# The last gathers, the merge, the gates and the sum of four experts: several blocks in a row, or one block in two halves of nodes, with TensorE adding two of every five node blocks

### What does this kernel compute?

```python
e = leaky_relu(a_src[src] + a_dst[dst], 0.2)       # every node is also its own neighbour
ee = exp(e - segment_max(e, dst)[dst])
alpha = ee / (segment_sum(ee, dst)[dst] + 1e-16)
agg = segment_sum(h[src] * alpha, dst) + b_gat     # 4 heads x 4 experts = 16 values of a node
scores = layernorm(agg, ln_gamma, ln_beta).reshape(M, HEADS, NUM_EXPERTS).mean(1)
topk_s, topk_i = top_k(scores, 2)
w = softmax(topk_s)
for ei in range(4):
    g = where(topk_i == ei, w, 0.0).sum(-1)        # the gate of a node for this expert
    out = out + g[..., None] * expert_output[ei]
return x + out
```

### What does the change do?

The separate blocks become one, `Finish`, without barriers between its parts. The 50 gathers are issued without waits between them and signal by halves of 25 node blocks. The outputs have six buffers instead of two (the last one is `g.room`; the experts' weights are freed sooner), all loaded at the start. Merge and gates are worked out for the first half of the nodes, two groups are added, then merge and gates for the second half, then the other eight groups. The products by heads and the comparisons use fewer and wider instructions. In each group VectorE adds three of the five node blocks. For the other two, ScalarE writes the gates onto the diagonals of four 128x128 matrices, TensorE adds `x` (with the identity) and the four outputs in PSUM, and ScalarE copies the sum back to `g.x`.

```diff
-class Combine:
...
+class Finish:
...
+    HALVES = 2
+    PER = NB // HALVES
+    SPACES = 6
+    BYDVE = 3
+
+    def run(self):
...
+        y = [s.sb(f"y{k}", [P, size])[:] for k in range(self.SPACES - 1)] + [g.room[:, 0:size]]
...
+        diag = [s.sb(f"diag{k}", [P, P]) for k in range(2 * EXPERTS)]
+        acc = [s.ps(f"acc{k}") for k in range(2)]
...
+                def load(i):
+                    sp.dma_start(y[i % self.SPACES], outputs[i * EXPERTS * P:(i + 1) * EXPERTS * P, :]
+                                 .rearrange("(q p) w -> p q w", p=P)).then_inc(loaded[i % self.SPACES], 16)
+
+                def store(i):
+                    lo, hi, full = i * SUPER, (i + 1) * SUPER, N // P
+                    if hi <= full:
+                        sp.dma_start(g.out[lo * P:hi * P, :].rearrange("(b p) d -> p b d", p=P),
+                                     g.x[:, lo:hi, :]).then_inc(out_stored, 16)
+                    else:
+                        sp.dma_start(g.out[lo * P:full * P, :].rearrange("(b p) d -> p b d", p=P),
+                                     g.x[:, lo:full, :]).then_inc(out_stored, 16)
+                        sp.dma_start(g.out[full * P:N, :], g.x[0:N - full * P, full, :]).then_inc(out_stored, 16)
+
+                for i in range(self.SPACES):
+                    load(i)
+                for i in range(groups):
+                    sp.wait_ge(used, i + 1)
+                    sp.wait_ge(read, (i + 1) * BYPE_)
+                    if i + self.SPACES < groups:
+                        load(i + self.SPACES)
+                    store(i)
+                sp.wait_ge(out_stored, 16 * (groups + 1))
+
+            @block.gpsimd
+            def _(pool):
+                pool.wait_ge(indexed, 1)
+                for b in range(NB):
+                    pool.indirect_dma_start(rows[:, b, :], None, sums,
+                                            bass.IndirectOffsetOnAxis(ap=ei[:, b:b + 1], axis=0)).then_inc(got[b // PER], 16)
+                for k in range(self.HALVES):
+                    pool.wait_ge(got[k], 16 * PER)
 
             @block.vector
             def _(v):
...
+                def prepare():
+                    ln.link(v.tensor_scalar(e1[:], g.end2[:], -1.0, 0.0, ALU.add, ALU.max))
+                    ln.link(v.tensor_copy(ei[:], e1[:]))
+                    v.sem_inc(indexed, 1)
+                    ln.link(v.tensor_tensor(none[:], g.end2[:], g.start2[:], ALU.is_le))
+                    ln.link(v.tensor_scalar(none[:], none[:], -BIG, None, ALU.mult))
+                    top = own[:, :, A:]
+                    ln.link(v.tensor_tensor(top, top, own[:, :, F:A], ALU.add))
+                    ln.link(v.scalar_tensor_tensor(out=top, in0=top, scalar=0.2, in1=top, op0=ALU.mult, op1=ALU.max))
+                    ln.link(v.memset(own[:, :, F:A], 1.0))
+                    v.wait_ge(par_got, 48)
+                def merge(k):
+                    now = slice(k * PER, (k + 1) * PER)
+                    both = [rows[:, now, :], own[:, now, :]]
+                    for e in range(EXPERTS):
+                        ln.mark(v.memset(worse[:, :, e:e + 1], float(EXPERTS - 1 - e)))
+                    v.wait_ge(got[k], 16 * PER)
+                    ln.link(v.tensor_tensor(both[0][:, :, A:], both[0][:, :, A:], wide(none[:, now], GH), ALU.add))
+                    ln.link(v.tensor_tensor(mt[:], both[0][:, :, A:], both[1][:, :, A:], ALU.max))
+                    for x in both:
+                        ln.mark(v.tensor_tensor(x[:, :, A:], x[:, :, A:], mt[:], ALU.subtract))
+                    ln.settle()
+                    v.sem_inc(shifted, 1)
+                    for n, x in enumerate(both):
+                        v.wait_ge(exped, 2 * k + n + 1)
+                        ln.mark(v.tensor_tensor(heads(x[:, :, 0:F]), heads(x[:, :, 0:F]), every(x[:, :, A:]), ALU.mult))
+                        ln.mark(v.tensor_tensor(x[:, :, F:A], x[:, :, F:A], x[:, :, A:], ALU.mult))
+                    ln.settle()
+                    x = both[0]
+                    ln.link(v.tensor_tensor(x[:, :, 0:A], x[:, :, 0:A], both[1][:, :, 0:A], ALU.add))
+                    ln.link(v.tensor_scalar(mt[:], x[:, :, F:A], 1e-16, None, ALU.add))
+                    ln.link(v.reciprocal(mt[:], mt[:]))
+                    ln.link(v.tensor_tensor(heads(c[:]), heads(x[:, :, 0:F]), every(mt[:]), ALU.mult))
+                def gate(k):
+                    now = slice(k * PER, (k + 1) * PER)
+                    ln.link(v.tensor_tensor(c[:], c[:], tall(par[:, 0, :]), ALU.add))
+                    ln.link(v.tensor_reduce(m[:], c[:], AX.X, ALU.add))
+                    ln.link(v.tensor_scalar(m[:], m[:], 1.0 / F, None, ALU.mult))
+                    ln.link(v.tensor_tensor(c[:], c[:], wide(m[:], F), ALU.subtract))
+                    ln.link(v.tensor_tensor(sq[:], c[:], c[:], ALU.mult))
+                    ln.link(v.tensor_reduce(r[:], sq[:], AX.X, ALU.add))
+                    v.tensor_scalar(r[:], r[:], 1.0 / F, EPS, ALU.mult, ALU.add).then_inc(var_ready, 1)
+                    ln.link(v.tensor_tensor(c[:], c[:], tall(par[:, 1, :]), ALU.mult))
+                    v.wait_ge(rooted, k + 1)
+                    ln.link(v.reciprocal(r[:], r[:]))
+                    ln.link(v.tensor_tensor(c[:], c[:], wide(r[:], F), ALU.mult))
+                    ln.link(v.tensor_tensor(c[:], c[:], tall(par[:, 2, :]), ALU.add))
+                    ln.link(v.tensor_reduce(sc[:], c[:].rearrange("p b (h e) -> p b e h", h=GH), AX.X, ALU.add))
+                    ln.link(v.tensor_scalar(sc[:], sc[:], 1.0 / GH, None, ALU.mult))
+                    ln.link(v.tensor_reduce(m[:], sc[:], AX.X, ALU.max))
+                    v.tensor_tensor(sq[:, :, 0:E_], sc[:], wide(m[:], E_), ALU.subtract).then_inc(scored, 1)
+                    for d in range(1, EXPERTS):
+                        n = EXPERTS - d
+                        ln.link(v.tensor_tensor(cmp_[:, :, 0:n], sc[:, :, 0:n], sc[:, :, d:], ALU.is_ge))
+                        ln.link(v.tensor_tensor(worse[:, :, d:], worse[:, :, d:], cmp_[:, :, 0:n], ALU.add))
+                        ln.link(v.tensor_tensor(worse[:, :, 0:n], worse[:, :, 0:n], cmp_[:, :, 0:n], ALU.subtract))
+                    ln.link(v.tensor_scalar(worse[:], worse[:], 1.5, None, ALU.is_lt))
+                    v.wait_ge(chances, k + 1)
+                    ln.link(v.tensor_tensor(sc[:], sq[:, :, 0:E_], worse[:], ALU.mult))
+                    ln.link(v.tensor_reduce(m[:], sc[:], AX.X, ALU.add))
+                    ln.link(v.reciprocal(m[:], m[:]))
+                    ln.link(v.tensor_tensor(gates[:, now, :], sc[:], wide(m[:], E_), ALU.mult))
+                    v.sem_inc(gated, 1)
+                def add(i):
+                    v.wait_ge(loaded[i % self.SPACES], 16 * (i // self.SPACES + 1))
+                    for q in range(EXPERTS):
+                        for j in range(self.BYDVE):
+                            x = g.x[:, i * SUPER + j, :]
+                            ln.mark(v.scalar_tensor_tensor(out=x, in0=y[i % self.SPACES][:, q, j * D:(j + 1) * D],
+                                                           scalar=gates[:, i * SUPER + j, q:q + 1], in1=x,
+                                                           op0=ALU.mult, op1=ALU.add))
+                        ln.settle()
+                    v.sem_inc(used, 1)
+                prepare()
+                merge(0)
+                gate(0)
+                add(0)
+                add(1)
+                merge(1)
+                gate(1)
+                for i in range(2, groups):
+                    add(i)
+            @block.scalar
+            def _(act):
+                def functions(k):
+                    now = slice(k * PER, (k + 1) * PER)
+                    act.wait_ge(shifted, k + 1)
+                    for x in (rows, own):
+                        act.activation(x[:, now, A:], x[:, now, A:], ACT.Exp).then_inc(exped, 1)
+                    act.wait_ge(var_ready, k + 1)
+                    act.activation(r[:], r[:], ACT.Sqrt).then_inc(rooted, 1)
+                    act.wait_ge(scored, k + 1)
+                    act.activation(sq[:, :, 0:E_], sq[:, :, 0:E_], ACT.Exp).then_inc(chances, 1)
+                def diagonals(n, b):
+                    if n >= 2:
+                        act.wait_ge(summed, n - 1)
+                    for q in range(EXPERTS):
+                        act.activation(diag[n % 2 * EXPERTS + q][:], g.ident[:], ACT.Copy,
+                                       scale=gates[:, b, q:q + 1]).then_inc(spread, 1)
+                def result(n, b):
+                    act.wait_ge(summed, n + 1)
+                    act.activation(g.x[:, b, :], acc[n % 2][:, 0:D], ACT.Copy).then_inc(read, 1)
+                blocks = [i * SUPER + self.BYDVE + j for i in range(groups) for j in range(BYPE_)]
+                early = 2 * BYPE_
+                functions(0)
+                act.wait_ge(gated, 1)
```

(155 more changed lines are left out.)

### What does the profiler show before the change?

How to read it: one execution, slowest core, us unless ns; L and a number is a source line. 1 busy time by engine, 2 the same in 40 slices (tenths; PEclk the granted TensorE clock), 3 DMA queues, 4 the chain that set the end, 5 groups by cost and what they waited for, 6 DMA issues and landing times. The chain is left out here.

```text
span 4598.0 us, 47652 instructions
## 1 busy us (share of the span) xinstructions
PE 2495.6 (54%) x9416; PEld 1798.8 (39%) x9416; DVE 3337.8 (73%) x9750; ACT 1863.2 (41%) x5930; POOL 2830.7 (62%) x2820
## 2 busy tenths in 40 slices
PE   0512212211138995765555555526599999999500
PEld 0311111111126773254444444415467667676300
DVE  8658788887765876688898888867466666666627
ACT  2134444444436341167777777735222222222000
POOL 3567777777731013477777777734477777777640
PEclk9955555555569997855555555556699999999755
DMA  3268888888846501356666666631122222222116
GB/s 98 74 239 313 305 300 301 306 306 315 306 161 262 230 21 48 132 194 221 222 221 221 222 220 220 216 132 20 36 59 60 62 57 65 61 55 61 46 51 238
DMA packets 246026, 767.63 MB, mean 167 GB/s; under 512 B 69075, under 2 KB 133965, under 8 KB 216077
## 3 DMA queue, kind: packets, MB, share of 16 engines
q1 hardware_dynamic: 121228, 518.93, 29.7%
q0 software_dynamic: 115632, 237.42, 18.2%
q10 hardware_dynamic: 8912, 8.79, 0.6%
HBM read 479.47 MB, written 285.46 MB: 166 GB/s over the span
## 5 line engine op out<-in xcount | busy, mean ns | idle before, releaser
L1996 POOL DMA_INDIRECT g1e_kv<-kvtable,g_src x782 | 825.6, 1056 | 242.8 <-issue 236.4
L2308 POOL DMA_INDIRECT x1l_ge<-rtable,x1e_src x832 | 805.3, 968 | 269.4 <-issue 251.7
L1092 POOL DMA_INDIRECT g0e_zg<-ztable,g_src x782 | 791.8, 1012 | 243.5 <-issue 238.0
L2068 ACT ACTIVATE g1e_kv<-g1e_kv 128x32 f32<-128x32 f32 x3128 | 690.5, 317 | 0.0
L2022 PE MATMUL g1e_pe<-g_wedge,g1e_eat 64*128 64x128 f32 x1564 | 414.8, 439 | 450.6 <-DVE g1e_kv L2105 428.7
L2022 PEld LDWEIGHTS g1e_pe<-g_wedge,g1e_eat 64*128 64x128 f32 x1564 | 350.1, 324 | 534.9 <-issue 526.3
L1201 PE MATMUL g0e_pt<-g0e_dg,g0e_xn 128*128 128x128 f32 x200 | 60.0, 455 | 752.1 <-ACT g0e_dg L1230 723.1
L1181 DVE SCALAR_TENSOR_TENSOR g0e_ob<-g0e_ob,g0e_wd,g0e_zg 128x256 f32<-128x256 f32 x782 | 381.7, 488 | 42.5 <-ACT g0e_zg L1261 16.0
L2536 PE MATMUL x1l_py<-x1r_w,l_room 128*128 128x256 f32 x1600 | 388.7, 387 | 27.3 <-DVE x1l_yb L2375 27.3
L1201 PEld LDWEIGHTS g0e_pt<-g0e_dg,g0e_xn 128*128 128x128 f32 x200 | 46.6, 321 | 781.0 <-ACT g0e_dg L1230 750.9
L2536 PEld LDWEIGHTS x1l_py<-x1r_w,l_room 128*128 128x128 f32 x1600 | 305.6, 193 | 113.5 <-DVE x1l_yb L2375 40.5
(11 more groups left out here) (470 smaller groups left out, 5274.3 us busy)
## 6 DMA issues: line engine op xcount, KB each, us to landing
gat_sums<-g0e_ob SPq DMA_DIRECT2D x46, 2193.0 KB, 8.4
g0e_ea<-in_edge_attr SPq DMA_DIRECT2D x46, 2176.0 KB, 14.5
msg_sums<-g1e_ob SPq DMA_DIRECT2D x46, 1156.0 KB, 4.6
qfirst<-f_zero SPq DMA_DIRECT2D x46, 1088.0 KB, 27.4
g1e_qd<-qfirst SPq DMA_DIRECT2D x46, 1088.0 KB, 5.3
expert_outputs<-x1l_yb SPq DMA_DIRECT2D x40, 640.0 KB, 3.0
x1g_y<-expert_outputs SPq DMA_DIRECT2D x10, 2560.0 KB, 9.6
g1e_ea<-in_edge_attr SPq DMA_DIRECT2D x46, 544.0 KB, 6.7
```

The lines of the kernel that those rows point to most:

```text
L1092: pool.indirect_dma_start(zg[h][:, k, :], None, ztable, bass.IndirectOffsetOnAxis(ap=g.src[:, col:col + 1], axis=0)).then_inc(z_got[h], 16)
L1996: pool.indirect_dma_start(kv[t % KV][:, k, 0:2 * MSG], None, kvtable, bass.IndirectOffsetOnAxis(ap=g.src[:, col:col + 1], axis=0)).then_in ...
L2068: ins = act.activation(vv, vv, ACT.Copy, scale=kv[t % KV][:, k, 2 * MSG + a:2 * MSG + a + 1])
L2308: pool.indirect_dma_start(ge[k][:, c, :], None, table, bass.IndirectOffsetOnAxis(ap=src[:, col:col + 1], axis=0)).then_inc(got[k], 16)
```

### What were the times without the change?

| | |
|---|---|
| median of 3 runs | 4600.87 us (4599.87 to 4601.27) |
| profiled execution | 4599.9 us, span 4598.0 us |
| busy over the span | PE 2495.6, PEld 1798.8, DVE 3337.8, ACT 1863.2, POOL 2830.7 us |
| mean granted TensorE clock | 0.702 |
| first of the 50 gathers | issued at 4388.65 us |
| VectorE's additions, 200 | 82.8 us busy, first at 4494.63, start of the last 4588.4 us |
| idle of VectorE before them | 12.4 us, of it 6.2 for loads of the outputs |
| an outputs load, 2560 KB, issue to landing | 8.9 / 9.6 / 10.3 us (min, median, max) |
| window 4400 to 4450 us | POOL 37.82 us busy, all others 0; clock 0.50 |

### Did it help?

Change in run time: -1.7%.

The changed kernel took 4525.34 us (median of four, 4516.11 to 4527.36), the kernel before 4601.07 us on the same chip (4599.87 to 4605.65): a ratio of 0.983, 95% interval 0.9818 to 0.9842, so about 76 us less. It is faster by more than 0.2%; the forecast was 4543 us with 4520 to 4568.

A forecast was written before the change was run, and what follows sets the result against it. It took three serial one-engine stretches (gathers, merge and gates, additions, these also against full DMA) as the bound; overlapped, eight groups end at 4522, plus 10 us slow TensorE and 9 us tail: span near 4541. Predicted 4543 us, 80% range 4520 to 4568.

The forecast's parts named there:

- the mechanism: End of the kernel: gathers, merge with gates, and additions, one after another before, would overlap; span some 57 us shorter.
- two limits: Final sum: VectorE's 200 additions at 0.414 us also run against a full DMA, share 1.00 at 353 GB/s.
- eight groups in about 43 us: Final sum after the second half's gates: eight groups of 12 VectorE additions with their waits, from 4479 to 4522 us.
- 48 us for the six early loads: Loads of expert outputs at the start of the block: 15.7 MB, about 48 us, sharing DMA engines with the gathers.
- The overlap of gathers and merge: First half of the nodes: 25th gather issued at about 4417 us, landing at 4432, merge and gates done at 4450.
- The term for gathers that land late beside the early loads: First half's gathers: issued by about 4417 us, landed at 4432, as six early loads share the DMA engines.
- long there: Second half's gathers, after two groups of 10 to 11 us on VectorE: already landed, so no wait for them.
- Merge and gates of a half: Merge and gates for each half of the nodes: half the data and fewer instructions, 18 us.
- the 10 us added for a slow TensorE: TensorE's blocks in the sum: low clock for some blocks, then the rise; 10 us more, to 4532 us.
- The tail: End of the kernel after the last addition: 9 us, to a span near 4541 us.
- The danger named for the other side: Sum: TensorE stays at 0.50, waiting for ScalarE, 6.6 us a block, 106 us for 16; slower by over 0.2%: 0.03.

### Why was the prediction right, and where its terms were off?

The kernel became 1.7% faster (4601.07 to 4525.34 us) because its last stretch, in which gathers, merge with gates, and the sum had followed one another, became an overlapped one with a shorter sum. From the start of the last scatter to the end it took 216.7 us before and 137.9 after. Undoing parts on the chip splits the 78.8 us. With VectorE alone adding, two buffers, and the merge held back until all gathers had landed, the new block took 199.2 us: 17.5 us come from the single block itself, among them 3.8 because the gathers start sooner and 4.4 because the gates' parameters are loaded ahead. (It was profiled in an execution that was some 90 us longer ahead of the stretch; the stretch itself showed no sign of that.) Letting the first half start early brings it to 169.9 us: 29.3 from the overlap. Six buffers and TensorE's two blocks of five together bring it to 137.9: 32.0 from the faster sum. The shares hold in this order, and each is a difference of two single traces; holding back the merge in the finished kernel costs 22.8 us and not 29.3. There the first merge starts 3.1 us later (39.0 instead of 35.9 us after the scatter, beside six early loads instead of two), and VectorE waits 5.0 us for the second half's gathers anyway, instead of 2.5.

The forecast was 4543 us. It had the mechanism right, and its number was nearer than its terms: counted from the start of the last scatter it had 159.7 us to the end (4541 less 4381.3), and 137.9 were measured, 21.8 less. 5.4 us of that don't show in the whole time, because the work ahead of the scatter happened to take that much longer in the profiled execution. That is luck. Step by step:

- **The sum had two limits, and the change lifts both.** The forecast said that VectorE would go from 20 to 12 additions a group and that early loads would take the transfers off the path, with eight groups in about 43 us. They took 42.7. The forecast's 48 us for the six early loads is a slip, since 15.7 MB at its 353 GB/s make 44.5; nothing hung on it. With VectorE adding everything the kernel took 4550.23 us, with two buffers 4550.48, with both 4556.7 (4608.52 for the kernel before on that chip): each limit alone is enough to lose most of what the faster sum gives. In the traces TensorE's help is worth 26.1 us with six buffers and only 10.2 with two, since the transfers then hold the sum (22.5 us of waits for loads).
- **The overlap of gathers and merge was right in kind and near in size.** The forecast had the first half landed at 4432 us and its gates done at 4450; they were at 4425.7 and 4442.4, although the gathers began some 3 us later than assumed. The term for gathers that land late beside the early loads was too large: I charged 15 us from the 25th issue to the merge, the 7 us that the kernel before shows between its last issue and its merge and 8 for the loads. It was 5.4 us (4420.3 to 4425.7). A gather landed 5.5 us after issue in the median (2.3 before), and of the 7 us before, more than 4 had been the way through a barrier, which is gone. The Trainium skill ("DMA: Bandwidth & Descriptors", "Queues, rings and completion order") says that a DMA engine takes its queues in turn, a packet of each; by that rule a gather would not have to wait for whole loads of another queue. The trace agrees: six loads took the engines at a share of 1.02 and 390 GB/s, and the gathers' landing grew by only 3.2 us.
- **The second half's gathers were not landed when VectorE came for them.** The forecast had them "long there" after the first two groups. VectorE waited 5.0 us for them (4453.4 to 4458.4): the last was issued at 4452.8 and landed 5.6 us later. This miss went against the kernel and was covered by the first half's earlier gates.
- **Merge and gates of a half** were put at 18 us and took 16.7 and 16.3.
- **The largest step that failed is the 10 us added for a slow TensorE.** The forecast said that TensorE at half clock would for some blocks be slower than VectorE, and that this would move the end. The clock did start at its lower level, 1.2 GHz (0.54 in the window 4470 to 4480 us), but stood at 1.00, 2.4 GHz, from 4480 on, after TensorE had worked without a gap since 4475.1; only one block of the sixteen had its eight records with the outputs at the lower clock (3.78 us, then 1.89). From there a block took 2.16 us, 4.3 us a group against VectorE's 5.36. TensorE's part of its first group of these was copied back 1.8 us after VectorE's, that of the next 0.7 us after, that of the third ahead of it; the last copy of its sums ended at 4511.9 us, VectorE's last addition at 4517.45. The slow blocks cost nothing on the path. The Trainium skill ("TensorE: Matmul & The Clock Gate", "What's actually happening") puts it so: "the default state is throttled, and activity releases the throttle". The windows agree: 0.50 with TensorE idle from 4460 to 4470 us, 1.00 in its dense work from 4480 on.
- **The tail** was put at 9 us as before and took 7.1.

Together: eight groups began at 4474.7 instead of 4479 (4.3 us), 10 us for the clock did not come, and the tail was 1.9 us shorter: some 16 us, the distance from the forecast span of 4541 to 4524.6 us. The danger named for the other side, a TensorE kept at the low clock in turns with ScalarE at 6.6 us a block, did not appear: at the high clock TensorE was busy 10.00 of every 10 us, with ScalarE 6.7 to 7.6, and a block took 2.16 us.

### What carries over to other kernels?

When a loop is near two limits at once (here 8.5 us of additions to a group with VectorE alone, 8.4 us a group when two buffers let the transfers set the pace), moving work off the engine pays in full only together with whatever relieves the transfers; test the two alone and together, since the gains do not add. Splitting a serial chain of gather, small arithmetic and bulk work into two halves of the data brings the bulk work forward, here by 29.3 us with two buffers and 22.8 in the finished kernel, where half the gathers take 31 us to issue. The cost of running the small arithmetic twice was covered here: 32.7 us for both halves against 33.4 in one (37.8 less the 4.4 us wait for parameters); that the wider instructions did this was not tested alone. Loading small parameters ahead is worth a look first: it gave 4.4 us. A cost of a helper engine belongs in the sum only if the helper is last: count how far it can fall behind before the end depends on it.

### What did the runs show of the hardware?

- Some gathers issued while VectorE works were issued a little slower: with the merge held back, and VectorE idle, an issue took 0.94 to 0.97 us in all 50 cases; with VectorE in its additions mostly 1.01 us, and in the merge and gates mostly 0.94 but up to 1.31 us. Over the 50 it made 1.3 us. That VectorE causes it is read from the coincidence and was not isolated.
- Early use of results starts transfers that meet the last gathers: the last one landed 5.6 us after issue with loads and stores beside it, 2.6 us without.
- With two buffers and transfers setting the pace (2.6 MB in and 0.6 MB out to a group) a window of 10 us showed 402 GB/s with the DMA share at 1.03.
